# Scan steps and expert units handled two at a time, and x statistics moved to ScalarE

**Profiler page.** One profiled execution on the slowest core, in us unless ns is written; L12 is line 12 of the kernel. 1 busy time (PEld: TensorE's weight loads), 2 busy tenths in 40 slices (PEclk: granted clock), 3 DMA queues, 4 the chain that ended last, 5 costly groups with the idle time before them and its releaser, 6 DMA issues.

```text
span 243.7 us, 3658 instructions
## 1 busy us (share of the span) xinstructions
PE 210.8 (87%) x854; PEld 146.8 (60%) x854; DVE 204.2 (84%) x499; ACT 166.5 (68%) x502; POOL 185.6 (76%) x227
## 2 busy tenths in 40 slices
PE   8819862958898876789997999999999999999995
PEld 4307541724566653457564767577777677676784
DVE  1887989989999999999999999999998898655320
ACT  4697998995989958767678998566674751433220
POOL 0486798999999999999999999999999767200000
PEclk9965998599999999999999999999999999999999
DMA  6687899697820320023173031203000000000000
GB/s 181 211 235 182 266 435 356 161 360 205 343 85 8 108 86 0 23 65 90 48 318 94 0 89 52 57 0 87 24 0 22 3 1 3 22 0 0 0 24 22
DMA packets 26965, 25.97 MB, mean 107 GB/s; under 512 B 1080, under 2 KB 25920, under 8 KB 26304
## 3 DMA queue, kind: packets, MB, share of 16 engines
q1 hardware_dynamic: 26656, 25.59, 32.6%
q10 hardware_dynamic: 288, 0.16, 0.2%
HBM read 24.56 MB, written 1.18 MB: 106 GB/s over the span
## 4 chain that ended last, share of the span: by engine, by line
PE 38%; POOL 27%; issue 13%; DMA 9%; SPq 9%; ACT 1%; DVE 1%; POOLq 0%; DVEq 0%; ACTq 0%
PE psU L662 17%; POOL acc L1083 14%; PE psD L534 12%; POOL dbu L1035 8%; DMA brows<-xdbl 6%; SPq L499 4%; DMA bb<-brows 3%; PE psM L640 3%; PE psH L541 2%; SPq L489 2%; PE psU L658 1%; POOL rs L1121 1%; SPq L492 1%; POOL dbu L1066 1%; ACT psA L687 1%
## 5 line engine op out<-in xcount | busy, mean ns | idle before, releaser
L662 PE MATMUL psU<-wup,hnT 128*128 128x352 f32 x288 | 95.2, 466 | 7.9 <-DVE hcat L851 4.3
L1035 POOL TENSOR_TENSOR dbu<-du,bb 128x512 f32<-128x512 f32 x64 | 81.5, 1290 | 4.5 <-DVE psH L927 4.0
L687 ACT ACTIVATE psA<-delta,aneg 128x127 f32<-128x127 f32 x256 | 78.1, 359 | 2.8 <-DVE psH L927 2.6
L927 DVE TENSOR_TENSOR_SCAN psH<-psA,dbu 128x512 f32<-128x512 f32 x64 | 76.7, 1219 | 2.2 <-POOL dbu L1066 1.1
L662 PEld LDWEIGHTS psU<-wup,hnT 128*128 128x128 f32 x288 | 51.6, 190 | 35.6 <-DVE hcat L851 8.8
L1083 POOL TENSOR_TENSOR acc<-acc,prod 128x512 f32<-128x512 f32 x42 | 53.6, 1275 | 4.4 <-DVE prod L937 3.0
L815 ACT ACTIVATE tg<-psU 128x176 f32<-128x176 f32 x80 | 25.0, 315 | 46.6 <-PE psU L662 46.0
L534 PE MATMUL psD<-wdn,hT 128*128 128x256 f32 x224 | 52.1, 379 | 0.0
L534 PEld LDWEIGHTS psD<-wdn,hT 128*128 128x128 f32 x224 | 41.8, 190 | 7.4
L937 DVE TENSOR_TENSOR prod<-psH,cc 128x512 f32<-128x512 f32 x64 | 42.0, 679 | 2.6 <-DMA cc<-brows 1.5
L1009 DVE SCALAR_TENSOR_TENSOR ag<-tg,psU 128x176 f32<-128x176 f32 x80 | 25.6, 330 | 15.0 <-ACT tg L815 14.5
(11 more groups left out here) (110 smaller groups left out, 217.1 us busy)
## 6 DMA issues: line engine op xcount, KB each, us to landing
cc<-brows SPq DMA_DIRECT2D x16, 512.0 KB, 3.9
bb<-brows SPq DMA_DIRECT2D x3, 2048.0 KB, 7.5
wup<-in_w_up SPq DMA_DIRECT2D x1, 1760.0 KB, 13.7
wdn<-in_w_down SPq DMA_DIRECT2D x1, 1664.0 KB, 16.7
wup<-in_w_up SPq DMA_DIRECT2D x1, 1408.0 KB, 8.5
x_sb<-in_x SPq DMA_DIRECT2D x4, 256.0 KB, 6.0
bb<-brows SPq DMA_DIRECT2D x1, 1024.0 KB, 6.0
out<-outb SPq DMA_DIRECT2D x8, 128.0 KB, 1.7
```

Source lines behind the costliest of these rows:

```text
L662: last = pe.matmul(dst, hnT[:, b % 2, k, lh * P:(lh + 1) * P], wup[:, j - 1, k, :], start=(k == 0), stop=(k == KT - 1))
L687: last = act.activation(dst[:, j, h, 1:], delta[:, b % 2, h, l0 + 1:l1], ACT.Exp, scale=aneg[:, h * DS + s0 + j:h * DS + s0 + j + 1])
L927: dve.tensor_tensor_scan(psH[:, i % 2], psA[:, i % DA_RING], dbu[:, i % DBU_RING], 0.0, ALU.mult, ALU.add).then_inc(s_scan, 1)
L1035: pool.tensor_tensor(tile(dbu[:, m % DBU_RING], m), du[:, b % 2, :, l0:l1].unsqueeze(1).broadcast_to(shape), bb[:, b % 2, s0:s0 + ns, l0:l ...
```

**Old kernel.**

| | us |
|---|---|
| measured, median of 3 | 245.17 (244.73 to 245.34) |
| the profiled execution's own time | 245.45 |
| its span | 243.7 |
| PE busy | 210.8 (87%) |
| DVE busy | 204.2 (84%) |
| ACT busy | 166.5 (68%) |
| POOL busy | 185.6 (76%) |

**Task.**

```python
# mixer: inner width 256, 16 states, driven by ctx_1024, gated by layernorm(x)
x = in_proj_w @ ctx;  u = silu(causal_conv4(x) + conv_b)
dt_lo, Bm, Cm = split(x_proj_w @ u)
delta = softplus(dt_proj_w @ dt_lo + dt_proj_b);  A = -exp(A_log)
state = state * exp(delta_t * A) + (delta_t * u_t) * B_t      # for each t
y_t = sum_n(state * C_t);  y = (y + D * u) * silu(layernorm(x))
x = x + tanh(g_xattn) * y
# experts: 2 shared + 8 routed (top 2), 176 hidden columns each
h = silu(xf @ wg.T) * (xf @ wu.T)        # 10 units, all computed
x = x + tanh(g_ffn) * (shared + 2.5 * top-2-weighted routed)
```

**Patch.** The state inputs (dbu) are computed, the ends kept, the heads fixed and the products with C formed for two scan steps in one instruction of twice the columns; the scan itself and the exponentials stay step by step. The first two inputs and the last two products stay single. The additions on GpSimd go over two steps at once, then fold the two halves, and take the last two steps one by one. In the experts, the gate columns of two units fill one PSUM bank and their up columns the other, so that tanh, gate and the shared product cover two units (352 columns); the routed product stays one for each unit. The bank of gates is free for the next pair after the gate, the bank of ups after the products. The sum of x and the sum of its squared deviations come from ScalarE's accumulated outputs and no longer from VectorE's statistics. All lists but SyncE's are ordered anew; below they are left out.

```diff
+PAIR = 2
...
+SINGLE_DBU = (0, 1)
+SINGLE_PROD = (STEPS - 2, STEPS - 1)
+
+def steps_of(m, single):
+
+    return (m, m + 1) if m in single else (m // PAIR * PAIR, m // PAIR * PAIR + PAIR)
...
-        dbu = sb("dbu", [P, DBU_RING, W])
+        dbu = sb("dbu", [P, DBU_RING, PAIR * W])
...
-        prod = sb("prod", [P, PROD_RING, W])
-        acc = sb("acc", [P, 2, W])
+        prod = sb("prod", [P, PROD_RING, PAIR * W])
+        acc = sb("acc", [P, 2, PAIR * W])
...
-        tg = sb("tg", [P, 2, FF])
-        ag = sb("ag", [P, 2, FF])
+        tg = sb("tg", [P, 2, 2 * FF])
+        ag = sb("ag", [P, 2, 2 * FF])
...
-                    unit = i
-                    t, j = divmod(unit, NU)
+                    t, j = divmod(i, NU)
                     b, lh = divmod(t, LH)
-                    if unit == 0:
+                    bank = j % 2
+                    if i == 0:
                         pe.wait_ge(d_wg, 16)
-                    if unit == 1 or unit == NU // 2:
-                        pe.wait_ge(d_wup[unit // (NU // 2)], 16)
+                    if i == 2 or i == NU // 2 + 1:
+                        pe.wait_ge(d_wup[i // (NU // 2)], 16)
                     if j == 0:
                         pe.wait_ge(s_hnT, t + 1)
-                    if unit >= 2:
-                        pe.wait_ge(s_mul, unit - 1)
-                    dst = psU[:, unit % 2, 0:2 * FF]
-                    if j == 0:
-                        dst = psU[:, unit % 2, 0:2 * FF + NE]
-                        for k in range(KT):
-                            last = pe.matmul(dst, hnT[:, b % 2, k, lh * P:(lh + 1) * P], wup0[:, k, :],
-                                             start=(k == 0), stop=(k == KT - 1))
-                    else:
-                        for k in range(KT):
-                            last = pe.matmul(dst, hnT[:, b % 2, k, lh * P:(lh + 1) * P], wup[:, j - 1, k, :],
-                                             start=(k == 0), stop=(k == KT - 1))
+                    if i >= 2 and bank == 0:
+                        pe.wait_ge(s_ag, i // 2)
+                    if i >= 2 and bank == 1:
+                        pe.wait_ge(s_mul, i - 1)
+                    cols = 2 * FF + (NE if j == 1 else 0)
+                    for k in range(KT):
+                        w = wup0[:, k, bank * 2 * FF:bank * 2 * FF + cols] if j < 2 else wup[:, j - 2, k, :]
+                        last = pe.matmul(psU[:, bank, 0:cols], hnT[:, b % 2, k, lh * P:(lh + 1) * P], w,
+                                         start=(k == 0), stop=(k == KT - 1))
                     last.then_inc(s_up, 1)
...
+                elif task == "z_sum":
+                    if i == 0:
+                        act.wait_ge(d_x0, 16)
+                    if i == 1:
+                        act.wait_ge(d_x, 16 * (B - 1))
+                    for h in range(LH):
+                        c = i * LH + h
+                        act.activation(zscrap[:, :], x_sb[:, i, h, :], ACT.Copy, accum_out=zsum[:, c:c + 1]).then_inc(s_zsum, 1)
+                        act.wait_ge(s_zsum, c + 1)
+                elif task == "z_square":
+                    act.wait_ge(s_zneg, i + 1)
+                    for h in range(LH):
+                        c = i * LH + h
+                        act.activation(zscrap[:, :], x_sb[:, i, h, :], ACT.Square, bias=zneg[:, c:c + 1],
+                                       accum_out=zsq[:, c:c + 1]).then_inc(s_zsq, 1)
+                        act.wait_ge(s_zsq, c + 1)
...
-                    act.wait_ge(s_up, i + 1)
+                    act.wait_ge(s_up, 2 * i + 1)
                     if i >= 2:
                         act.wait_ge(s_ag, i - 1)
-                    act.activation(tg[:, i % 2, :], psU[:, i % 2, 0:FF], ACT.Tanh, scale=0.5).then_inc(s_tanh, 1)
+                    act.activation(tg[:, i % 2, :], psU[:, 0, 0:2 * FF], ACT.Tanh, scale=0.5).then_inc(s_tanh, 1)
...
-            def mul(unit):
-
-                t, j = divmod(unit, NU)
+            def mul(pair):
+
+                t, p = divmod(pair, NU // 2)
                 b, lh = divmod(t, LH)
-                if j == 0 and t >= 2:
+                if p == 0 and t >= 2:
                     dve.wait_ge(s_tr, NG * (t - 1))
-                dve.wait_ge(s_ag, unit + 1)
-                dst = hcat[:, t % 2, j * FF:(j + 1) * FF]
-                up = psU[:, unit % 2, FF:2 * FF]
-                if j < 2:
-                    last = dve.tensor_tensor(dst, ag[:, unit % 2, :], up, ALU.mult)
-                else:
-                    if j == 2:
-                        dve.wait_ge(s_w, t + 1)
-                    last = dve.scalar_tensor_tensor(dst, up, wtok[:, b % 2, lh, j - 2:j - 1], ag[:, unit % 2, :],
-                                                    ALU.mult, ALU.mult)
-                last.then_inc(s_mul, 1)
+                dve.wait_ge(s_up, 2 * pair + 2)
+                dve.wait_ge(s_ag, pair + 1)
+                if p == 0:
+                    dve.tensor_tensor(hcat[:, t % 2, 0:2 * FF], ag[:, pair % 2, :], psU[:, 1, 0:2 * FF],
+                                      ALU.mult).then_inc(s_mul, 2)
+                    return
+                if p == 1:
+                    dve.wait_ge(s_w, t + 1)
+                for h in range(2):
+                    j = 2 * p + h
+                    c = slice(h * FF, (h + 1) * FF)
+                    dve.scalar_tensor_tensor(hcat[:, t % 2, j * FF:(j + 1) * FF], psU[:, 1, c],
+                                             wtok[:, b % 2, lh, j - 2:j - 1], ag[:, pair % 2, c],
+                                             ALU.mult, ALU.mult).then_inc(s_mul, 1)
...
-                    dve.tensor_copy(ends[:, i % HALF, :], psH[:, i % 2].rearrange("p (c l) -> p c l", l=P)[:, :, P - 1]
-                                    ).then_inc(s_ends, 1)
+                    k = i % HALF + 1 - PAIR
+                    dve.tensor_copy(ends[:, k:k + PAIR, :].rearrange("p k c -> p (k c)"),
+                                    states(i + 1 - PAIR, i + 1).rearrange("p (c l) -> p c l", l=P)[:, :, P - 1]
+                                    ).then_inc(s_ends, PAIR)
...
-                    b, s0, ns, l0, l1 = step_range(i)
-                    dve.wait_ge(s_scan, i + 1)
+                    m0, m1 = steps_of(i, SINGLE_PROD)
+                    dve.wait_ge(s_scan, m1)
                     k = i // CC_STEPS
                     dve.wait_ge(d_cc[k % CC_RING], 16 * (k // CC_RING + 1))
-                    if i >= PROD_RING:
-                        dve.wait_ge(*added(i - PROD_RING))
-                    c = cc[:, k % CC_RING, i % CC_STEPS * NS:(i % CC_STEPS + 1) * NS, :]
-                    dve.tensor_tensor(tile(prod[:, i % PROD_RING], i), tile(psH[:, i % 2], i),
-                                      c.unsqueeze(2).broadcast_to([P, ns, EH, l1 - l0]), ALU.mult).then_inc(s_prod, 1)
-                elif task == "z_stats":
-                    if i == 0:
-                        dve.wait_ge(d_x0, 16)
-                    if i == 1:
-                        dve.wait_ge(d_x, 16 * (B - 1))
-                    for h in range(LH):
-                        dve.bn_stats(zst[:, i * LH + h, :], x_sb[:, i, h, :]).then_inc(s_zst, 1)
-                    dve.wait_ge(s_zst, LH * (i + 1))
-                    for h in range(LH):
-                        dve.bn_aggr(zmv[:, i * LH + h, :], zst[:, i * LH + h, :]).then_inc(s_zmv, 1)
+                    if m0 >= PAIR * PROD_RING:
+                        dve.wait_ge(*added(i // PAIR * PAIR - PAIR * PROD_RING + PAIR - 1))
+                    c = cc[:, k % CC_RING, m0 % CC_STEPS * NS:(m0 % CC_STEPS + m1 - m0) * NS, :]
+                    dve.tensor_tensor(by_state(part(prod, PROD_RING, m0, m1)), by_state(states(m0, m1)),
+                                      c.unsqueeze(2).broadcast_to([P, (m1 - m0) * NS, EH, P]),
+                                      ALU.mult).then_inc(s_prod, m1 - m0)
...
-                    dve.scalar_tensor_tensor(ag[:, i % 2, :], tg[:, i % 2, :], 1.0, psU[:, i % 2, 0:FF], ALU.add,
+                    dve.scalar_tensor_tensor(ag[:, i % 2, :], tg[:, i % 2, :], 1.0, psU[:, 0, 0:2 * FF], ALU.add,
                                              ALU.mult).then_inc(s_ag, 1)
...
-                if m >= DBU_RING:
-                    pool.wait_ge(s_scan, m - DBU_RING + 1)
-                shape = [P, ns, EH, l1 - l0]
-                pool.tensor_tensor(tile(dbu[:, m % DBU_RING], m),
+                if m >= PAIR * DBU_RING:
+                    pool.wait_ge(s_scan, m - PAIR * DBU_RING + PAIR)
+                ns = NS * (m1 - m0)
+                shape = [P, ns, EH, P]
+                pool.tensor_tensor(by_state(part(dbu, DBU_RING, m0, m1)),
                                    du[:, b % 2, :, l0:l1].unsqueeze(1).broadcast_to(shape),
                                    bb[:, b % 2, s0:s0 + ns, l0:l1].unsqueeze(2).broadcast_to(shape),
-                                   ALU.mult).then_inc(s_dbu, 1)
```

(91 more changed lines are left out.)

201 lines of the change are left out of this document (87 added, 114 removed).

**Outcome.** The edit saved 1.7% of the run time.

The changed kernel takes 240.76 us (median of 4 runs, 240.49 to 241.38) against 245.25 us for the kernel before in the same job (4 runs, 244.73 to 245.42): ratio 0.9828, 95% interval 0.9811 to 0.9846, so 4.5 us faster by the medians.

The account below looks back on a forecast made before the run. Three engines share the limit, GpSimd setting the middle's pace; only TensorE idle time removed after its first expert matmul counts. GpSimd's 5 us, plus VectorE's help, against a bank loss, was taken as net 5 us: 240.2 us, range 235.8 to 245.5.

Parts of the forecast that it names:

- TensorE's idle time after the first of them: TensorE after its first expert matmul: the end moves only by the idle time removed there, a net 5 us.
- the saving on GpSimd alone: GpSimd from 55 to 157 us: 16 joined input products, some 7 additions and 8 fixes save about 5 us.
- a further gain from VectorE: VectorE's shorter work and slack should shorten TensorE's waits besides GpSimd's 5 us; no separate size for the end time.
- a loss at the banks: Experts' PSUM banks: next gate matmul waits for joined tanh and gate; a 1024-column state product holds VectorE about 1.2 us.
- 4.0 us for a gated y: A TensorE wait quoted as idling in the middle until GpSimd and VectorE hand it work: 4.0 us.
- The case that it set out for the other side: Late bank release during scans idles TensorE 0.2 us per pair, 30 pairs, beyond 5 us saved: 246.5 us; slower 0.18.
- the one engine that sets the pace: GpSimd, full in the middle (20.00 of 20 us), sets the pace, so its 5 us is the mixer's gain.
- VectorE's slack: VectorE in the middle: its slack should shorten TensorE's waits besides GpSimd's 5 us; no size given.
- The row that the prediction quoted: Profile of the middle, 80 to 100 us: GpSimd full at 20.00 us, VectorE nearly so at 19.21 us.
- The price of a join: Fixed part saved by each joined instruction: about 0.16 us on GpSimd, 0.14 us on VectorE.
- some 10 us: VectorE over the whole kernel: what 31 joined state products and 40 joined gates are worth.

**Why the prediction was right, and where its reasoning was off.**

**The time and the sum.** The prediction said 240.2 us (235.8 to 245.5), faster; measured are 240.76 us against 245.25 us, ratio 0.9828 (0.9811 to 0.9846). It reasoned that the expert matmuls don't change and that only TensorE's idle time after the first of them can shrink, by about 5 us. That held: the first one starts at 50.9 us (50.8 us before), TensorE's waits from there to 165 us fell from 14.8 to 10.1 us, and the span from 243.7 to 238.8 us. But the 5 us stood there as the saving on GpSimd alone, and a further gain from VectorE and a loss at the banks were set against each other without a number. That the sum came out within 0.6 us is in part luck, since a saving of 6.8 us on GpSimd without VectorE's brought nothing (below). One of the two waits that it quoted, 4.0 us for a gated y, ends at 42.5 us, ahead of the first expert matmul, and so outside the time that by its own words could shrink. The case that it set out for the other side, 0.2 us for each of 30 pairs, gives 240.2 + 6 = 246.2 us and not the stated 246.5 us.

**The main cause.** Joining instructions takes their fixed part away from GpSimd and VectorE, which are both nearly full in the middle (73.5 and 72.3 us busy of 75 in the kernel before), in lists that are ordered for the pairs. Three runs of the changed kernel show it. With GpSimd's joins split again (busy 184.6 us instead of 175.9 us) it takes 247.4 us, ratio to the kernel before 1.0087 (1.0055 to 1.0120); with VectorE's joins (and tanh) split again and GpSimd's kept 245.5 us, ratio to the kernel before 1.0022 (0.9982 to 1.0063); with all of them split 247.3 us. So either half of the work, put back alone, undoes the gain, and both together cost no more than GpSimd's. (In five of the ten runs with VectorE's joins split 0.7 us of the 4.5 us were left.) In the middle, 80 to 155 us, the changed kernel has VectorE busy 72.5 and GpSimd 72.8 us of 75; with VectorE's joins split it is VectorE that is fuller (73.6 against 71.6 us), with GpSimd's split it is GpSimd (73.1 against 70.0 us), and in both TensorE gets less done (67.8 and 67.0 us instead of 69.3 us). Between the points at which tile 1 and tile 4 are handed to the experts the same matmuls are done. There the kernel before takes 68.3 us with GpSimd busy 67.2 and VectorE 66.0 us, and the changed kernel 64.3 us with 62.5 and 62.4 us. With VectorE's joins split it takes 67.1 us (64.0 and 66.0 us), with GpSimd's split 67.0 us (65.3 and 62.8 us): each time 1.1 to 1.8 us more than the busier of the two. What stays open is how much of these losses comes from lists that were fitted to the joined durations and so may make any longer work dearer than it need be.

**GpSimd alone as the pace: off.** The prediction took GpSimd for the one engine that sets the pace, its 5 us for the gain, and VectorE's slack for an extra. GpSimd's inputs and fixes joined in the kernel before took 6.8 us off its busy time, and the kernel was not faster: 247.4 us against 245.3 us, ratio 1.0062 (1.0024 to 1.0100). Its profile loses 1.8 us ahead of the experts and gains 1.0 us behind that; VectorE, 72.3 us busy of 75 in the middle before, stayed at 72.6 us. The row that the prediction quoted had VectorE at 19.21 us of 20: nearly full was as binding as full. With only tanh, gates and shared products split the changed kernel takes 242.9 us, with only the state products and ends split 243.4 us, so each VectorE part is worth some 2 us, the second one hardly clear of the noise. The loss from the gates does not arise in the middle: 1.6 us of the 2.3 us by which the span grew lie between the experts' tiles 4 and 7.

**The price of a join: right on GpSimd, some twice too high on VectorE.** Expected were 0.16 us on GpSimd and 0.14 us on VectorE. Two inputs in a row on GpSimd took 2.50 us and one joined input 2.37 us, so 0.13 us; over the span GpSimd lost 9.7 us of busy time (185.6 to 175.9 us). Two state products in a row on VectorE took 1.27 us and a joined one 1.22 us, so 0.05 us. The 0.14 us came from mean durations, and the records of neighbours overlap. Splitting all of VectorE's joins, 95 instructions with ends and shared products, added 7.8 us to its busy time (193.3 to 201.1 us) with GpSimd's kept, and 5.4 us with GpSimd's split too, so 0.06 to 0.08 us each. The "some 10 us" for 71 joins on VectorE are thus an estimated 4 to 6 us (71 x 0.05 to 0.08). VectorE's busy time fell by 10.9 us in all (204.2 to 193.3 us), in part because the statistics of x left it.

The Trainium skill, "VectorE: DVE Perf Modes", section "The TRN2 errata", states for a float32 tensor_tensor add of N columns (N + 151) / 0.96 ns and that many small tiles pay the fixed part for each. By that rule 512 and 1024 columns take an estimated 691 and 1224 ns, and the durations of the state products agree: 679 and 1217 ns. They don't show its fixed part, an estimated 157 ns, as a saving: a join saved 0.05 us by the timeline.

For GpSimd the Trainium skill, "GPSIMD Engine Reference", section 3.1, gives about 2.6 cycles of 1.2 GHz, so an estimated 2.17 ns, for an element of a two-input operation. The trace agrees, with (2357 - 1271) / 512 = 2.12 ns from the additions of 512 and 1024 columns; what was joined keeps its elements, and they are nearly all of the cost.

**The banks as a loss: there, but outweighed.** The prediction set against the gain that the next gate matmul must wait for a joined tanh and gate. This wait came: 2.7 us in all between 51 and 165 us, where the kernel before had none for a gate. But the waits for products to leave the banks fell from 7.7 to 0.3 us, so the two banks together cost 3.0 us instead of 7.7 us. The same pairing in the kernel before, with its old lists thinned out and three tasks moved, took 263.4 us, with TensorE at 21.4 us of 25 from 180 to 205 us. How much of that is the banks and how much the lists was not separated.

**What the prediction had no term for: the lists.** It took the durations for the whole change. With GpSimd's inputs and fixes and VectorE's products and ends joined in the kernel before, nearly under its old lists, the time was 254.5 us against 245.2 us (ratio 1.0371), with VectorE only 68.7 and GpSimd 69.2 us busy of 75. With all joins split again in the changed kernel, so new lists and banks with the old durations, it was 247.3 us against 245.6 us (ratio 1.0082): by themselves they bring nothing. How these 2 us divide among coarser signals, banks, lists that fit other durations and the statistics on ScalarE was not tried, nor were the new lists with the old banks.

**What to carry to other kernels.**

When two engines that feed each other are both over 95% busy in a stage, shortening one of them may show next to nothing (here 1.0 us behind the first expert matmul for 6.8 us less work); look at the busier one that is left, and test the change by putting each engine's part back alone. Take the saving of a join from two instructions in a row on the timeline and not from mean durations. Where every engine follows a written list, joined work may need lists of its own: the scan's joins, part of a gain of 4.5 us with new lists, cost 9 us under nearly the old ones. And look for the gain where the fed engine waits, here 4.0 of 4.9 us between the experts' tiles 1 and 4, not in the total of busy time.

**What was not expected of the hardware.**

Records of neighbouring instructions overlap. On GpSimd an input of 512 columns shows a mean of 1290 ns, yet two in a row end after 2.50 us. The difference of means (193 ns for a join) therefore overstates what a join saves (0.13 us by the timeline, 8.7 us over the 61 instructions of the run that split them, 0.14 us each). On VectorE the overstatement is larger: 141 ns by the means of the state products, 0.05 us by the timeline. On ScalarE a pass with an accumulated output over 256 columns took 411 ns as a copy and 506 ns as a square with a bias for each partition.
